# Expert weights loaded as 32x32 blocks inside the attention loop and transposed by VectorE; the copy of the sums put between two exponentials

## What was changed

The loads, TensorE transposes and ScalarE copies of the 21 weight tiles in `project` are taken out; only the router's small gate tile is still transposed there. In the attention loop the queue of SyncE issues nine more DMAs for each group of the first seven turns of four groups (28 groups), right behind the store of the sums: they bring g, u and d in runs of 32 floats, so that each 32x32 block lands where its transpose belongs. After the last row pieces VectorE transposes u, d and g, in instructions of 3584 columns in blocks of 32x32, and splits g. GpSimd splits u and d. The waits for the parts are now one for each weight. In `attend` ScalarE's copy of a finished group's sums (`take_pv`) moves from behind the second exponential of the slot to between its two.

```diff
-            if 1 <= n <= 4:
-                for at in range(RING + 4 * (n - 1), min(RING + 4 * n, 3 * FC)):
-                    load_raw(at)
...
-        def turn_weights(at):
-            if at < 3 * FC:
-                pe.wait_ge(raw_loaded[at % RING], 16 * (at // RING + 1))
-            else:
-                pe.wait_ge(gate_loaded, 16)
-            if at >= 2:
-                pe.wait_ge(w_copied, at - 1)
-            size = width(at)
-            for c, block in enumerate(raw_blocks(at)):
-                mm = pe.transpose(w_bank[at % 2][:, size * c:size * (c + 1)], block, k.ident[0:size, 0:size])
-            mm.then_inc(w_turned, 1)
+        def turn_gate():
+            pe.wait_ge(gate_loaded, 16)
+            for c in range(C):
+                mm = pe.transpose(gate_bank[:, E * c:E * (c + 1)], gate_raw[:, P * c:P * (c + 1)], k.ident[0:E, 0:E])
+            mm.then_inc(gate_turned, 1)
...
-        def copy_weights(at):
-            act.wait_ge(w_turned, at + 1)
-            if at == 2 * FC:
-                act.wait_ge(consts, CONSTS)
-            if at == 3 * FC:
-                act.wait_ge(gate_zero, 1)
-            src = w_bank[at % 2][:, 0:C * width(at)]
-            nc.scalar.activation(turned_home(at), src.rearrange("p (c n) -> p c n", c=C), ACT.Copy).then_inc(w_copied, 1)
+        def copy_gate():
+            act.wait_ge(gate_turned, 1)
+            act.wait_ge(gate_zero, 1)
+            nc.scalar.activation(k.gateT[:, :, 0:E], gate_bank.rearrange("p (c n) -> p c n", c=C), ACT.Copy
+                                 ).then_inc(gate_copied, 1)
...
         divide(TURNS - 2)
+        pool.wait_ge(u_turned, 1)
+        nc.gpsimd.tensor_copy(k.uT[0][:], k.uT_turned[:]).then_inc(u_hi, 1)
+        pool.wait_ge(u_hi, 1)
+        nc.gpsimd.tensor_tensor(k.uT[1][:], k.uT_turned[:], k.uT[0][:].bitcast(F32), ALU.subtract).then_inc(u_lo, 1)
+        pool.wait_ge(d_turned, 1)
+        nc.gpsimd.tensor_copy(k.dT[0][:], k.dT_turned[:]).then_inc(d_hi, 1)
         divide(TURNS - 1)
+        pool.wait_ge(d_hi, 1)
+        nc.gpsimd.tensor_tensor(k.dT[1][:], k.dT_turned[:], k.dT[0][:].bitcast(F32), ALU.subtract).then_inc(d_lo, 1)
...
+        def blocks(h, a):
+
+            here = slice(SQUARE * a, SQUARE * (a + 1))
+            for w, full in ((k.g, k.g_blocks), (k.u, k.u_blocks)):
+                src = w[bass.ds(P * h, P), :].rearrange("(b j) (c a i) -> c a j b i", j=SQUARE, a=4, i=SQUARE)
+                dst = full[here, :, bass.ds(P * h, P)].rearrange("j c (b i) -> j c b i", i=SQUARE)
+                for c in range(C):
+                    sp.dma_start(dst[:, c], src[c, a]).then_inc(blocks_loaded, 16)
+            src = k.d[:, bass.ds(P * h + SQUARE * a, SQUARE)].rearrange("(b j) i -> j b i", j=SQUARE)
+            dst = k.d_blocks[here, bass.ds(h, 1), :].rearrange("j o (b i) -> j (o b) i", i=SQUARE)
+            sp.dma_start(dst, src).then_inc(blocks_loaded, 16)
+
         def group(h, i, first):
             put_max(sp, FOUR * h + i + 1, i + 1, h)
             sp.wait_ge(scores_ready, 2 * TILES * (FOUR * h + i + 1))
             if i == 1 and not first:
                 replicate(h - 1)
             put_pv(h, i)
-
+            blocks(h, i)
+
+        sp.wait_ge(k.consts, CONSTS)
         for i in range(FOUR):
             group(0, i, True)
             if i == 0:
-                sp.wait_ge(k.w_turned, k.w_tiles)
                 sp.dma_start(k.wo_raw[:], k.wo.rearrange("(c p) n -> p c n", p=P)).then_inc(wo_loaded, 16)
...
         def exponential(h, i, t):
-            for half in range(2):
-                half_exponential(act, h, i, t, half)
+            half_exponential(act, h, i, t, 0)
+            if t == BEHIND - 1 and i > 0:
+                take_pv(h, i - 1)
+            half_exponential(act, h, i, t, 1)
 
         def take_pv(h, i):
             g = FOUR * h + i
...
         with act.Fori(0, TURNS - 1) as h:
             for i, t in turn_slots(False):
                 exponential(h, i, t)
-                if t == BEHIND - 1:
-                    take_pv(h, i - 1)
         for i, t in turn_slots(True):
             exponential(TURNS - 1, i, t)
-            if t == BEHIND - 1:
-                take_pv(TURNS - 1, i - 1)
...
         dve.wait_ge(scores_ready, 2 * TILES * (GROUPS - 2))
         dve.wait_ge(v_ready, 2 * GROUPS)
-        for i, (w, parts) in enumerate(((k.gT_full, k.gT), (k.uT_full, k.uT), (k.dT_full, k.dT))):
-            if i == 2:
-                dve.wait_ge(max_loaded[FOUR - 1], 32 * TURNS)
-            nc.vector.tensor_copy(parts[0][:], w[:]).then_inc(w_hi, 1)
-            dve.wait_ge(w_hi, i + 1)
-            nc.vector.tensor_tensor(parts[1][:], w[:], parts[0][:].bitcast(F32), ALU.subtract).then_inc(w_lo, 1)
-
-
-    k.att_lo, k.wo_lo, k.w_lo, k.pv_free, k.pv_moved = att_lo, wo_lo, w_lo, pv_free, pv_moved
+        dve.wait_ge(blocks_loaded, 16 * (TURNS - 1) * 4 * (2 * C + 1))
+
+        def flat(x):
+            return x[:].rearrange("p a n -> p (a n)")
+
+        nc.vector.transpose(flat(k.uT_turned), flat(k.u_blocks)).then_inc(u_turned, 1)
+        dve.wait_ge(max_loaded[FOUR - 1], 32 * TURNS)
+        nc.vector.transpose(flat(k.dT_turned), flat(k.d_blocks)).then_inc(d_turned, 1)
+        nc.vector.transpose(flat(k.gT_turned), flat(k.g_blocks)).then_inc(g_turned, 1)
+        dve.wait_ge(g_turned, 1)
+        nc.vector.tensor_copy(k.gT[0][:], k.gT_turned[:]).then_inc(g_hi, 1)
+        dve.wait_ge(g_hi, 1)
+        nc.vector.tensor_tensor(k.gT[1][:], k.gT_turned[:], k.gT[0][:].bitcast(F32), ALU.subtract).then_inc(g_lo, 1)
+
+    k.g_lo, k.u_lo, k.d_lo = g_lo, u_lo, d_lo
...
-                pe.wait_ge(k.w_lo, 3)
+                pe.wait_ge(k.g_lo, 1)
...
+        pe.wait_ge(k.u_lo, 1)
...
+        pe.wait_ge(k.d_lo, 1)
...
-        k.gT_full, k.uT_full, k.dT_full = (at(f"{n}T_full", shape, AT_TURNED + 14 * KB * i)
-                                           for i, (n, shape) in enumerate(zip("gud", shapes)))
+        k.g_blocks, k.u_blocks, k.d_blocks = (at(f"{n}_blocks", shape, AT_TURNED + 14 * KB * i)
+                                              for i, (n, shape) in enumerate(zip("gud", shapes)))
+        k.gT_turned, k.uT_turned, k.dT_turned = (at(f"{n}T_turned", shape, AT_V + 14 * KB * i)
+                                                 for i, (n, shape) in enumerate(zip("gud", shapes)))
         k.gT, k.uT, k.dT = ([at(f"{n}T_{p}", shape, start + 14 * KB * i, F32R)
-                             for p, start in (("hi", AT_V), ("lo", AT_TURNED))]
+                             for p, start in (("hi", AT_TURNED), ("lo", AT_V))]
                             for i, (n, shape) in enumerate(zip("gud", shapes)))
```

More of the change, by code:

```diff
@@ L140, in project @@
     assert base[0] - k_base(nc) <= AT_GATE
-    RING = 8
-    ring = [k.at(f"raw{i}", [P, D], (AT_WO if i < 4 else AT_EARLY_END) + 2 * KB * (i % 4)) for i in range(RING)]
     gate_raw = k.at("gate_raw", [E, D], AT_GATE_RAW)
@@ L145, in project @@
     turn_banks = [k.bank[:, i, :] for i in range(4)]
-    w_bank = [k.bank[:, 2 + i, :] for i in range(2)]
+    gate_bank = k.bank[:, 2, 0:C * E]
     kq_bank = [k.bank[:, 4 + i, :] for i in range(2)]
@@ L175, in project @@
     consts = sem("consts")
-    raw_loaded = [sem(f"raw_loaded{i}") for i in range(RING)]
     gate_loaded = sem("gate_loaded")
-    w_turned, w_copied = sem("w_turned"), sem("w_copied")
+    gate_turned, gate_copied = sem("gate_turned"), sem("gate_copied")
     gate_zero, gate_lo = sem("gate_zero"), sem("gate_lo")
@@ L220, in project @@
     TILE_HOOK = {0: (0, 1), 3: (2, 3)}
-    W_TILES = 3 * FC + 1
-    W_PLACES = [(1, 6)] + [(n, hook) for n in (2, 3, 4, 6, 7) for hook in (2, 6)]
-    W_HOOKS = {place: (2 * at, 2 * at + 1) for at, place in enumerate(W_PLACES)}
+    GATE_PLACE = (7, 6)
     ROW_PLACES = [(QUERIES[1], m) for m in range(C)] + [(n, hook) for n in range(QUERIES[1] + 1, N_JOBS)
@@ L227, in project @@
     ROW_HOOKS = {place: step for step, place in enumerate(ROW_PLACES)}
-    assert len(ROW_HOOKS) == EARLY and 2 * len(W_HOOKS) == W_TILES
+    assert len(ROW_HOOKS) == EARLY
     NORM_PLACES = (((2, 2), (2, 4), (2, 6), (3, 1), (3, 3), (3, 5)), ((6, 0), (6, 2), (6, 4), (6, 5), (6, 6), (6, 7)))
     NORM_HOOKS = {place: (u, part) for u in range(2) for part, place in enumerate(NORM_PLACES[u])}
[L232 to L248, removed]
     x_rows = k.x.rearrange("b s d -> (b s) d")
@@ L284, in load_weights @@
             sp.dma_start(wraw[:, :, lo:hi], src).then_inc(w_loaded[i], 16)
[L286 to L294, removed]
-            else:
-                src = k.d[:, P * m:P * (m + 1)].rearrange("(c p) f -> p c f", p=P)
-                dst = ring[n % RING][:].rearrange("p (c f) -> p c f", c=C)
-            sp.dma_start(dst, src).then_inc(raw_loaded[n % RING], 16)
         def store(n):
@@ L326, in sync @@
         load(nc.sync, 1)
-        load_raw(0)
-        load_raw(1)
         load_weights(2, k.wq)
@@ L331, in sync @@
         load_x(nc.sync, 0)
-        for n in range(2, RING):
```

(35 more changed lines are left out.)

## The program it belongs to

```python
# x (4, 256, 512), ctx (4, 1601, 512), all float32
n = layernorm(x)                                   # no gain, no bias, eps 1e-5
q = n @ Wq                                         # 32 heads of 16
k, v = ctx @ Wk, ctx @ Wv                          # 8 key/value heads of 16, each for 4 query heads
x = x + (softmax(q k^T / 4) v) @ Wo                # 1601 keys, no mask
hid = layernorm(x)
p = softmax(hid @ gate_w.T)                        # gate_w (16, 512); the best 2 of 16 experts, made to sum to 1
w = the two shares, zero for the other experts
h = silu(hid @ g.T) * (hid @ u.T)                  # g, u (16*56, 512) = (896, 512)
out = x + einsum('bei,hei,be->bh', h, d, w)        # d (512, 896): all experts are computed, then weighted
```

## Baseline

| | |
|---|---|
| Time, median of 3 | 827.76 us |
| Profiled execution, its time | 826.6 us |
| Span of that execution | 824.9 us |
| PE busy | 811.0 us (98%) |
| VectorE (DVE) busy | 650.7 us (79%) |
| ScalarE (ACT) busy | 553.7 us (67%) |
| GpSimd (POOL) busy | 110.7 us (13%) |
| PE on the chain that ended last | 90% |
| DMA | 56277 packets, 74.23 MB; busy share of the 16 DMA engines 0.99 in 0 to 40 us, 0.29 in 200 to 400 us |
| Granted TensorE clock | 0.999 |

### One profiled run, no edit

The page is one execution under the profiler, slowest core; times in us unless marked ns, Lnnn a source line. Parts: engine busy times, 40 slices in busy tenths (PEclk is TensorE's granted clock), DMA queues, the critical chain, the costliest instruction groups (busy, mean ns, idle before and its releaser), DMA issues.

```text
span 824.9 us, 19913 instructions
## 1 busy us (share of the span) xinstructions
PE 811.0 (98%) x6682; PEld 462.9 (56%) x6682; DVE 650.7 (79%) x861; ACT 553.7 (67%) x1031; POOL 110.7 (13%) x271
## 2 busy tenths in 40 slices
PE   8999999999999999999999999999999999999998
PEld 7988777544444444444444444444444458888886
DVE  3545667699999999999999999999999988533434
ACT  4655333488888888888888888888888963311111
POOL 3800100221000200200200200200120402000000
PEclk9999999999999999999999999999999999999999
DMA  9998564242322332243123222322330040000101
GB/s 311 354 280 220 179 193 141 86 108 65 78 62 60 71 83 60 47 93 74 48 65 83 66 62 65 89 59 50 86 67 25 27 124 14 1 0 1 52 0 52
DMA packets 56277, 74.23 MB, mean 90 GB/s; under 512 B 14109, under 2 KB 38173, under 8 KB 56241
## 3 DMA queue, kind: packets, MB, share of 16 engines
q1 hardware_dynamic: 49824, 61.16, 28.4%
q10 hardware_dynamic: 6417, 12.59, 4.5%
HBM read 56.02 MB, written 17.70 MB: 89 GB/s over the span
## 4 chain that ended last, share of the span: by engine, by line
PE 90%; ACT 3%; issue 3%; DMA 1%; DVE 1%; ACTq 0%; POOL 0%; POOLq 0%
PE psum L103 26%; PE psum L1073 26%; PE psum L1034 16%; PE psum L1054 15%; PE psum L401 3%; ACT pv L1143 1%; DMA tok<-in_ctx_dram 1%; PE psum L414 1%; ACT probs L1126 1%; PE psum L1107 1%; ACT probs L1161 1%; PE psum L497 1%; PE psum L503 0%; PE psum L1574 0%; PE psum L461 0%
## 5 line engine op out<-in xcount | busy, mean ns | idle before, releaser
L1192 DVE TENSOR_REDUCE piece_max<-psum 128x2 f32<-128x804 f32 x512 | 488.2, 993 | 36.8 <-PE psum L1034 33.4
L1126 ACT ACTIVATE probs<-psum 128x512 f32<-128x512 f32 x790 | 429.1, 597 | 59.7 <-PE psum L1054 36.8
L1073 PE MATMUL psum<-probs,vg 128*32 128x256 f32 (+1 forms) x3328 | 264.4, 391 | 5.6 <-ACT pv L1143 5.0
L1034 PE MATMUL psum<-ks,qs 48*128 48x402 f32 x1024 | 208.0, 398 | 0.7 <-DVE piece_max L1192 0.4
L1054 PE MATMUL psum<-qs,ks 50*128 50x512 f32 x790 | 175.5, 429 | 0.0
L1034 PEld LDWEIGHTS psum<-ks,qs 48*128 48x128 f32 x1024 | 95.9, 184 | 109.6 <-issue 71.6
L1073 PEld LDWEIGHTS psum<-probs,vg 128*32 128x32 f32 (+1 forms) x3328 | 66.5, 107 | 123.2 <-ACT probs L1126 98.5
L1054 PEld LDWEIGHTS psum<-qs,ks 50*128 50x128 f32 x790 | 84.9, 181 | 65.5 <-ACT probs L1126 64.1
L843 POOL COPY vg<-v 128x192 f32 (+1 forms) x64 | 15.2, 268 | 319.8 <-PE psum L1073 319.6
L615 DVE TENSOR_TENSOR tokTlo<-psum,tokThi 128x512 fp32r<-128x512 f32 (+1 forms) x60 | 37.6, 667 | 22.4 <-ACT tokThi L520 22.3
L520 ACT ACTIVATE tokThi<-psum 128x512 fp32r<-128x512 f32 (+1 forms) x60 | 32.0, 587 | 29.8 <-PE psum L401 29.7
(11 more groups left out here) (157 smaller groups left out, 744.5 us busy)
## 6 DMA issues: line engine op xcount, KB each, us to landing
ks<-k_parts SPq DMA_DIRECT2D x64, 200.1 KB, 3.7
tok<-in_ctx_dram ACTq DMA_DIRECT2D x10, 1024.0 KB, 6.3
ks<-k_parts SPq DMA_DIRECT2D x64, 100.1 KB, 3.5
qs<-q_parts SPq DMA_DIRECT2D x64, 64.0 KB, 3.1
raw_pv<-pv SPq DMA_DIRECT2D x32, 128.0 KB, 2.5
k_parts<-outhi SPq DMA_DIRECT2D x12, 256.0 KB, 2.2
k_parts<-outlo SPq DMA_DIRECT2D x12, 256.0 KB, 2.7
q_parts<-outhi SPq DMA_DIRECT2D x8, 256.0 KB, 3.1
```

Source lines behind the costliest of these rows:

```text
L1034: mm = pe.matmul(bank[:, half, 0:PIECE], qs[i % FOUR][rows, P * j:P * (j + 1)], ks[i % FOUR][rows, STARTS[piece]:STARTS[piece] + PIECE], s ...
L1073: mm = pe.matmul(pv_bank[32 * j:32 * (j + 1), :], vg[i % 2][0:keys(t), t, :], probs[s % FOUR][0:keys(t), S * j:S * (j + 1)], start=t == 0, ...
L1126: nc.scalar.activation(probs[s % FOUR][0:keys(t), HALF * half:HALF * (half + 1)], score_bank[n % HALVES % 3][0:keys(t), :], ACT.Exp, scale ...
L1192: nc.vector.tensor_reduce(both[:, :, step:step + 1], bank[:, :, 0:PIECE], AX.X, ALU.max).then_inc(rows_free, 1)
```

## Forecast, written ahead of the run

The prediction took TensorE to bound the kernel nearly everywhere. From 827.8 us it subtracted 10 for the transposes and 4 for the copy of the sums, giving 813.8, rounded up to 815 us for new small waits, range 809 to 830.

## Measured

Slower: a run takes 2.7% more time than it did.

The changed kernel takes 854.3 us (median of 4 runs, 846.77 to 866.97) against 827.66 us: ratio 1.0274, 95% interval 1.0214 to 1.0334. The profiled execution is that longest one (span 865.2 us, mean granted clock 0.954). The other three have no trace; their mean granted clock was 0.966 to 0.980, and before the change it was 0.999.

The account below looks back on a forecast made before the run.

Parts of the forecast that it names:

- a slack of about 2.4 us: SyncE's queue in the attention loop: estimated room before nine more DMAs would make the maxima late for TensorE.
- TensorE bounds the kernel: Whole kernel: TensorE is busy 811.0 of 824.9 us, so work taken from it and new waits before it count.
- Taking out the 84 transposes: Expert weights' transposes on TensorE: they take 10.9 us, nearly all of it gained, about 10 us.
- Moving the copy of the sums: Attention loop: copying half a slot earlier removes most of 30 TensorE waits, 5.0 us in total, gaining about 4 us.
- ScalarE's idle time: Attention loop: ScalarE was said to have enough idle time to take the later half exponential; no size given.
- The late transposes and splits: VectorE and GpSimd work on the weights after the last row pieces: claimed to stay off the path, costing nothing.
- VectorE's five passes: VectorE, 651 to 671 us: five passes were said to fit where six of 2 to 5 us plus 2.3 idle stood.
- The way to the other side: SyncE's queue: maxima held up 1 us beyond the slack in 28 groups, adding 28 us, 842 us; chance of slower 0.21.
- The 1536 short packets for each group: Block loads in the attention loop: packets of 128 bytes that might hold the maxima up 1 us beyond the slack.

## Review

### Why the prediction was wrong

The main cause is the place of the nine block loads in SyncE's queue, ahead of the maxima. TensorE then waits for the maxima seven times, 9.6 us in all, and after two of these waits runs for 24 and 48 us at half its clock. With the same loads moved behind the maxima, and nothing else changed, the kernel took 827.34 us, ratio 0.9996 (0.9984 to 1.0009) to the kernel before, against 1.0274 for the change as made, and the attention loop fell from 533.8 to 494.3 us. The step that failed is the one that left the queue out of the sum, on a slack of about 2.4 us read from one group; of the two gains that the sum did count, one came out at 6.8 us instead of 10 and the other at under 1 us instead of 4. Step by step:

- **TensorE bounds the kernel, and what counts is a wait put before it.** Right.
- **Taking out the 84 transposes gives about 10 us.** The mechanism was right, the term too large: the first stage became 6.8 us shorter in the changed kernel, and 5.0 to 7.7 us in the four kernels built from it. TensorE's busy time there fell by 8.6 us (152.3 to 143.7), not by 10.9, and its idle time rose by 1.8 us: it now waits three times, 0.2 to 1.2 us at 37 to 46 us, for a tile that VectorE or ScalarE is still working on, which it did not before.
- **Moving the copy of the sums gives about 4 us.** Wrong. With that move alone the kernel took 826.77 us beside 827.45 us. A slot loses its 0.25 us and the next one takes 0.27 us more, because the second exponential of the slot is late. The step that failed is that ScalarE's idle time could take the delay: the idle time is not where the delay falls.
- **The late transposes and splits stay off the path.** Wrong. GpSimd's 7.85 us subtraction for d ran beside VectorE's small normalisations; one took 8.75 us instead of 0.55, TensorE waited 4.1 us, and its clock was at half for 6.8 us. The stage took 50.3 us instead of 43.6. VectorE's five passes did not fit either: they took 23.8 us (684.39 to 708.15) where the six had taken 20.0. I added up each engine's own durations and did not ask what they do to each other. With the subtraction elsewhere the same hold appeared elsewhere: 3.56 us for a 0.29 us operation of the router, 4.83 us for another normalisation. The Trainium skill, "SBUF — State Buffer", section "Who interferes with whom", says that GpSimd has only the port pair that it shares with VectorE, that the instruction which gets the pair first keeps it for its whole length while the other is blocked, that `tensor_scalar` can need it, and that a VectorE operation with two SBUF inputs collides with a GpSimd operation that reads SBUF. The trace agrees: the 8.75 us belong to a `tensor_scalar` and the 3.56 us to an addition of two SBUF operands, while operations with one operand in PSUM kept their 0.68 us beside the subtraction.
- **The way to the other side: the nine loads hold the maxima up, about 2.4 us of slack, 28 groups, 842 us.** This was the mechanism, held to be the less likely case. Its timing was read from a group inside a turn of four, and there it nearly holds: the maxima's load, which needs 2.5 us, goes out 4.2 to 4.7 us before the next group's first scores, as against 4.9 to 5.0, and in one group of each turn 3.0 us; no wait appears. The end of a turn was missed. There three loads of the sums stand in the queue as well; the lead was 4.0 us already before the change, and it fell to 1.35 us. So there were 7 waits of 1.1 to 1.9 us, six of them at ends of turns, not 28 of 1 us.
- **What the waits cost beyond themselves was not in the sum at all.** From the first scores of one group to those of the next, the seven intervals that end in a wait took 9.7 us more than the same ones before the change, no more than the waits themselves. The rest is clock. In two stretches, 24 and 48 us, the granted clock was at half, and the three groups that lie mostly in them took 26.2, 26.6 and 25.8 us instead of 16.1: 30 us more. 9.7 and 30 make the 40.1 us of the loop. The runs without a trace fit that. As an estimate, their mean granted clocks of 0.980, 0.977 and 0.966 mean 34, 39 and 58 us at half the clock, 7 us of it outside the loop; at 0.42 us lost for each such us of the loop (30 of 72), added to 835 us (the profiled span less 30), their spans come to 846, 848 and 856 us, and 845.1, 848.7 and 856.5 were measured.

The 1536 short packets for each group were named as the thing that delays. They are not: with runs of 512 bytes and 2 KB, and the same number of loads and bytes in the same place (a kernel that leaves out the placing of the blocks), the kernel took 861.39 us and had the seven waits. It is the 4.5 us for which the nine loads occupy the queue while they are issued.

Left open: no kernel here shows the 6.8 us of the first stage in the final time. In each of the four places tried for GpSimd's subtraction a wait of TensorE of 3.3 to 4.3 us, and 6.8 us at half the clock, took them back.

### What to carry to other kernels

When a queue carries both small moves that TensorE waits for and bulk loads that nobody waits for soon, put the bulk behind the small moves, and look for the one place of the loop's period where the queue is fullest; a slack read from an ordinary iteration says nothing about it. Price a new TensorE wait by the clock as well as by its length. Before work goes to GpSimd, list VectorE's operations that will run beside it with two SBUF inputs, or as `tensor_scalar` on SBUF, since a 0.5 us operation can then last as long as GpSimd's.

### What the runs showed that was not expected

- After a wait of 1.3 or 1.9 us the granted clock fell to half and stayed there for 48 or 24 us, though TensorE was busy 100% of that time. It does not do so each time: in the changed kernel it followed two of the seven waits, and the four timed runs spread over 20 us; in the kernel with long runs it followed four of seven, for 10 to 44 us. The Trainium skill, "TensorE: Matmul & The Clock Gate", section "What's actually happening", has the same two levels, 1.2 and 2.4 GHz, with nothing between.
- A DMA's time on the issuing queue hardly depends on its number of runs: four loads took 1.95 us with 128 runs each and 1.97 us with 32.
- In the changed kernel the load that waits for a 16 KB store is issued 2.0 to 2.7 us after it; right behind a 1 MB load it was issued 5.3 us after it.
- GpSimd and VectorE can hold each other in turn: with the subtraction for d placed early, VectorE's subtraction for g took 6.74 us instead of 4.18, until 3.7 us after GpSimd's cast had ended, and GpSimd's subtraction then took 11.36 us instead of 7.84, until 7.7 us after VectorE's had ended. Each ended about its own length after the other's, so the two ran one after the other.
